# A three-stage recurrent and local-attention kernel on TensorE: state products in 32-column tiles, another start and other order strings

## The chip, the cores and the metric

One core of a Trainium2 chip runs the program. The metric is the time of one execution on the device in microseconds (us); three runs of the kernel before are at hand, and one more execution was profiled. TensorE (PE in the profile, PEld for its weight loads), VectorE (DVE), ScalarE (ACT), GpSimd (POOL) and SyncE (SP, which issues transfers) have queues of their own, each in order, and meet through semaphores.

## The reference, cut to what matters

The input is X of 4 x 1024 x 256. Everything is float32.

```python
# stage 1 on x = layernorm(X): 16 heads of width 16
Q, K, V = X @ q1.T, X @ k1.T, X               # (b, l, 16, 16)
W  = K[..., :, None] * V[..., None, :]        # one 16 x 16 state per head and token
G  = clip(sigmoid(X @ gw.T)); Gc = exp(clip(cumsum(log(G)))) + 1e-6
R  = silu(K @ sw.T)
O1 = einsum(Q, cumsum(W * R / Gc) * Gc)
E  = V[:, 1:] - O1[:, :-1]
K2 = sigmoid(X[:, :-1] @ k2.T / 16 * 0.02)
O2 = einsum(leaky(Q) , cumsum(K2 outer E))
x  = X + layernorm((O1 + O2) @ c_proj.T)
# stage 2 on layernorm(x): two layers, 8 heads of width 64
h  = shift_token(x); q, k, v = split(h @ wqkv)
q, k = rotary(l2norm(q) * qs), rotary(l2norm(k) * ks)
x  = x + local_attention(q, k, v, window 128) @ wo
x  = x + (a * gelu(g)) @ w2 + b2              # a, g from layernorm(shift_token(x)) @ w1
# end: x + layernorm(stage 2)
```

The two running sums over tokens (cumsum) are what the state tiles below hold from one chunk of 128 tokens to the next.

## The kernel before, in words

**Work and units.** Each of the four sequences is a unit (threads A, B, C, D are units 0 to 3) and is walked in 8 chunks of 128 tokens. A chunk goes through the stages of STAGES: ln0, xT, qT, kT, tok, s1a, s1b, cum, gcT, o1, shift, tok2, s2a, s2b, o2, cproj for stage 1, then for each of the two layers tab, h, v, qk, rot, qkT, sA, sB, p0 to p3, rdT, av, wo, xs, h2T, w1g, w1a, w1g2, w1a2, w2, and out. Each unit has tiles and two banks of PSUM of its own (psum[u], 1024 columns).

**Order.** Every engine has its own program. A stage function per engine yields after each turn, and walk() takes the turns of the four units in the order of a string in PERIOD, one letter a turn (TensorE 212 letters, VectorE 256, ScalarE 156, GpSimd 94, SyncE 41). BEGIN says at which turn and chunk each unit stands where the string starts. So the units are in different stages at any time, and the four strings and the starts were written out ahead. Two periods at the start and two at the end are unrolled, in which units without a chunk are left out; five turns of a loop lie between. Semaphores pe_done, act_done, dve_done and pool_done of each unit count the steps in the order of PE_STEPS and its like, and an engine waits for the count of the step that it needs.

**Stage 1 of a chunk.** Keys K (KT, transposed to Ktok) and values V are 128 tokens by 256. read_out (lines 684 and 690) adds to PSUM the part of the past, state times query, and the part within the chunk, masked scores times values: the latter in 32 passes of 32-column weights, each head pair j writing to the 32 partitions from j*PAIR (PAIR is 32). Then outer makes the state product of the chunk in the second bank: for each t of LT = 2 a matmul of k_tok (128 tokens x 128) with the values (128 x 128), line 698. Only the 16x16 blocks on the diagonal of each 128x128 are wanted. A float32 matmul is two passes in the trace, so outer is 4 passes. VectorE's grow_state then multiplies the 128x256 product out of PSUM by head1, a mask of 8 columns, into tmp (line 971, step dS1 or dS2) and adds it to the state S1 or S2 (line 977). tmp is KTf, the first half of the OWN slot of V. TensorE's tok2 waits for dS1, and cproj for dS2.

**GpSimd** does small work: rstd by a power (line 414), halo columns (418), gdot (431), gcb and Vu (451 and 455, which gcT and o1 on TensorE await), acc (459), bd2 (465), rnorm by a power (506), rdb (511), the bias row (525).

**ScalarE** copies out of PSUM and applies Exp (K2T, egate, eL, e0 to e3), Ln (lnG) and Gelu, all through the helper of line 537; the table loads are placed automatically.

**Start.** SyncE issues q1w, k1w, k2w, cw, gwb and swb (line 300, semaphore w_first), then its order string: rows of x (line 339), x1 (343), and at unit A's tab turn the table and all weights of the layers. GpSimd fills all constants and zero tiles (line 390), makes the masks (394, 405) and counts made2. TensorE and VectorE begin with a wait for all of made2 and w_first, GpSimd for w_first, ScalarE for made2.

## Time and profile before

| what | value |
|---|---|
| time before, median of 3 runs | 2076.86 us (2074.66 to 2077.59) |
| time of the profiled execution | 2074.95 us |
| span in the profile, first to last instruction | 2073.2 us |
| granted TensorE clock, mean | 0.984 |
| TensorE matmul busy | 1951.6 us |
| VectorE busy | 1599.4 us |
| ScalarE busy | 1004.6 us |
| GpSimd busy | 627.1 us |

The span is 1.75 us shorter than the execution's own time, which also holds what lies around the instructions. Busy time of TensorE counts the time in which at least one matmul runs; matmuls overlap, so the mean of one is longer than its share. VectorE's and GpSimd's times are those of their instructions. The rows further down are whole lines of the page and of answers to questions put to the trace; a line number there is one of the kernel before.

### The profile page before, as it was taken

The numbers are of one execution on the slowest core, as the hardware profiler recorded it, in microseconds if no ns is written. First come the engines' busy times: TensorE is split into PE (matmuls) and PEld (weight loads), VectorE is DVE, ScalarE is ACT, GpSimd is POOL, SyncE is SP. The second block draws the span as 40 slices with busy tenths as digits, with TensorE's granted clock in tenths as the row PEclk, the third lists the DMA queues.
The fourth block names the chain that finished last, engine by engine and source line by source line (L and its number), as shares of the span: only waits on it lengthen the run. The fifth ranks groups of instructions, "written<-read, shape, count | busy, mean of one in ns | idle before, by whom it ended". The sixth has DMA issues, their size and how long they took to land.

```text
span 2073.2 us, 44250 instructions
## 1 busy us (share of the span) xinstructions
PE 1951.6 (94%) x14464; PEld 1432.1 (69%) x14464; DVE 1599.4 (77%) x4864; ACT 1004.6 (48%) x2519; POOL 627.1 (30%) x896
## 2 busy tenths in 40 slices
PE   6999999999999999999999999999999999999996
PEld 4576765787667876577765777667776678766785
DVE  6976699577995679957799567996689866898664
ACT  2346344564355533555436454355543555535543
POOL 3432233222332223322233222432123322243220
PEclk9999999999999999999999999999999999999998
DMA  6010110010000100001000011000110001100010
GB/s 216 1 35 24 36 33 6 30 45 26 23 13 24 46 30 20 13 24 48 28 19 13 24 49 34 13 22 15 50 34 12 23 14 52 32 12 24 12 47 22
DMA packets 58756, 64.52 MB, mean 31 GB/s; under 512 B 15996, under 2 KB 41104, under 8 KB 58512
## 3 DMA queue, kind: packets, MB, share of 16 engines
q1 hardware_dynamic: 53904, 57.24, 8.4%
q10 hardware_dynamic: 4608, 4.20, 0.6%
q8 instruction: 133, 2.18, 0.4%
q14 instruction: 111, 0.91, 0.1%
HBM read 19.43 MB, written 4.19 MB: 11 GB/s over the span
## 4 chain that ended last, share of the span: by engine, by line
PE 43%; issue 26%; DVE 12%; POOL 8%; DMA 2%; SPq 1%; ACT 1%; POOLq 0%; DVEq 0%; ACTq 0%
PE psum L911 6%; PE psum L822 6%; PE psum L925 6%; PE psum L845 5%; PE psum L889 3%; PE psum L880 3%; PE psum L812 3%; PE psum L863 2%; DMA row<-X 2%; POOL zz L506 2%; PE psum L829 2%; POOL qT L511 1%; POOL rstd L414 1%; DVE big L964 1%; PE psum L917 1%
## 5 line engine op out<-in xcount | busy, mean ns | idle before, releaser
L414 POOL TENSOR_TENSOR rstd<-ve,mhalf 128x1 f32<-128x1 f32 x192 | 117.3, 611 | 695.6 <-DVE ve L956 375.9
L911 PE MATMUL psum<-hT,w 128*128 128x128 f32 x2560 | 324.8, 278 | 2.1 <-ACT hT L537 1.8
L911 PEld LDWEIGHTS psum<-hT,w 128*128 128x128 f32 x2560 | 304.4, 192 | 26.0 <-issue 20.9
L537 ACT ACTIVATE big<-big,gr 128x256 f32<-128x256 f32 (+1 forms) x512 | 294.1, 577 | 56.3 <-DVE gr L1144 56.0
L506 POOL TENSOR_TENSOR zz<-zz,mhalf 128x16 f32<-128x16 f32 x64 | 186.3, 2911 | 177.3 <-DVE zz L1098 177.3
L822 PE MATMUL psum<-wqkv,hT 128*128 128x512 f32 x512 | 232.5, 597 | 0.0
L1138 DVE CUSTOM_DVE_ANT_0 big<-psum,band 128x256 f32<-128x256 f32 (+1 forms) x512 | 187.1, 402 | 14.0 <-issue 13.3
L925 PE MATMUL psum<-w,big 128*128 128x256 f32 (+1 forms) x768 | 190.9, 391 | 0.8 <-DVE big L1197 0.8
L537 ACT ACTIVATE hT<-psum 128x256 f32<-128x256 f32 x128 | 49.2, 384 | 291.0 <-PE psum L803 127.3
L537 ACT ACTIVATE big<-psum 128x512 f32<-128x512 f32 (+2 forms) x192 | 136.0, 717 | 111.3 <-PE psum L822 108.6
L537 ACT ACTIVATE big<-psum,b1g 128x128 f32<-128x128 f32 (+1 forms) x384 | 111.8, 368 | 146.5 <-PE psum L911 93.8
L822 PEld LDWEIGHTS psum<-wqkv,hT 128*128 128x128 f32 x512 | 94.4, 190 | 119.6 <-issue 113.5
L1197 DVE SCALAR_TENSOR_TENSOR big<-psum,b1a,big 128x128 f32<-128x128 f32 (+1 forms) x384 | 115.9, 345 | 66.6 <-PE psum L911 48.0
L537 ACT ACTIVATE qT<-psum 128x512 f32<-128x512 f32 (+1 forms) x160 | 88.6, 554 | 158.7 <-PE psum L716 61.4
L925 PEld LDWEIGHTS psum<-w,big 128*128 128x128 f32 (+1 forms) x768 | 135.3, 189 | 42.1 <-issue 27.4
L845 PE MATMUL psum<-K,qT 64*128 64x256 f32 (+1 forms) x1024 | 142.4, 391 | 21.6 <-ACT K L537 15.6
L537 ACT ACT_TABLE_LOAD x119 | 152.7, 1283 | 13.4 <-PE psum L707 11.0
L964 DVE TENSOR_TENSOR big<-psum,tri 128x1024 f32<-128x1024 f32 x128 | 154.7, 1214 | 1.8 <-PE psum L676 1.1
L676 PE MATMUL psum<-big,V 64*128 64x512 f32 x512 | 141.5, 632 | 14.3 <-DVE big L964 7.9
L863 PE MATMUL psum<-ident,big 128*128 128x128 f32 x960 | 136.3, 277 | 2.0 <-DVE big L1154 1.4
L863 PEld LDWEIGHTS psum<-ident,big 128*128 128x128 f32 x960 | 107.6, 141 | 33.5 <-issue 20.8
L845 PEld LDWEIGHTS psum<-K,qT 64*128 64x128 f32 x1024 | 91.1, 187 | 53.1 <-issue 29.9
(140 smaller groups left out, 3683.4 us busy)
## 6 DMA issues: line engine op xcount, KB each, us to landing
K<-K SPq DMA_DIRECT2D x64, 256.0 KB, 2.4
V<-V SPq DMA_DIRECT2D x64, 256.0 KB, 2.5
K<-x SPq DMA_DIRECT2D x32, 128.0 KB, 2.1
x<-x SPq DMA_DIRECT2D x32, 128.0 KB, 2.4
out<-V ACTq DMA_DIRECT2D x32, 128.0 KB, 1.7
hT<-X SPq DMA_DIRECT2D x64, 56.0 KB, 1.9
wqkv<-wqkv SPq DMA_DIRECT2D x2, 1536.0 KB
w<-w SPq DMA_DIRECT2D x2, 1364.0 KB
```

What stands on the lines that cost most here:

```text
L414: g.tensor_tensor(rstd[u][:, :], ve[u][:, :], mhalf[:, 0:1], ALU.pow).then_inc(*I(u, name))
L506: g.tensor_tensor(rnorm[u][:, :], ssq[u][:, :], mhalf[:, :], ALU.pow).then_inc(*I(u, f"rnorm_{l}"))
L537: return nc.scalar.activation(out_, in_, func, **kw)
L676: ins = mm(psum[u][:, r * BANK:(r + 1) * BANK], k_rows[u][rows, t, :], sc[u][rows, BANK * t:BANK * (t + 1)], start=True, stop=True)
L822: ins = mm(S[:, n * BANK:(n + 1) * BANK], hT[u][:, k, 1 - k:1 - k + P], wqkv_s[l][:, k, n * INNER:(n + 1) * INNER], start=k == 0, stop=k = ...
L845: ins = mm(S[:, c0 + P * keys.start:c0 + P * keys.stop], qrT[u][rows, i, :], K[u][rows, slots, i, :], start=True, stop=True)
L863: ins = tr(S[:, c0:c0 + P], big[u][:, p0:p0 + P], ident[:, :])
L911: ins = mm(S[:, c + n * P:c + (n + 1) * P], w1_s[l][:, k, o + j * P:o + (j + 1) * P], hT[u][:, k, 1:P + 1], start=k == 0, stop=k == KD - 1)
L925: ins = mm(S[:, 0:D], big[u][0:m, 768 + j * P:768 + (j + 1) * P], w2_s[l][0:m, j, :], start=j == 0, stop=j == HT - 1)
L964: v.tensor_tensor(kept_scores(u, half).rearrange("p (h n) -> p h n", h=LPT), psum[u][:, :].rearrange("p (h n) -> p h n", h=LPT), tri[:, No ...
L1138: ins = v.tensor_tensor_reduce(big[u][:, 256 * h + P * keys.start:256 * h + P * keys.stop], S[:, c0 + P * keys.start:c0 + P * keys.stop], ...
L1197: ins = v.scalar_tensor_tensor(big[u][0:m, 768 + j * P:768 + (j + 1) * P], a, b1a[l][0:m, j:j + 1], big[u][0:m, j * P:(j + 1) * P], ALU.ad ...
```

## The change

- outer makes, for each t, four matmuls of 32 columns of k_tok with the 32 value columns of the same two heads, to partitions j*32 and columns t*32 of the bank: 8 matmuls for 2, and a product of 128x64 for 128x256.
- VectorE's part of the state update is a copy of these 128x64 into dS, in the part of K that Ktok held (own_heads). The rest goes to GpSimd (grow_state there): two instructions spread dS by head1 into KTf (E1 or E2), a third adds it to the state (S1 or S2). tmp of the last normalisation of stage 1 is hn. ScalarE's v turn of layer 0 also waits for S2.
- Start: the first rows of x of all four units are issued first, then q1w, k1w, k2w, the two gate weights on a semaphore of their own, then cw. VectorE fills band, VE, S1, S2 and row127 with zeros, GpSimd the rest. The waits at each engine's start go to the first reader: TensorE starts after one mask and waits for masks and weights in qT and for zeros in o1; VectorE waits for masks ahead of bd1 and for the gate weights ahead of rdot; GpSimd waits for gate weights at gdot and zeros at Vu.
- All five order strings and the starting points are others. GpSimd has 102 turns in a period, the other engines as many as before. In the new strings unit D leads, A and C follow, B is last; before, B led, with A and D near it and C last. At the beginning D's turns up to s1a on TensorE and A1a on VectorE come before any X of another unit.

```diff
-POOL_STEPS = ["XT_halo", "ln0_rstd", "gdot", "XT_keep", "O1_halo", "gcb", "Vu", "acc", "bd2", "O1_keep",
+POOL_STEPS = ["XT_halo", "ln0_rstd", "gdot", "XT_keep", "O1_halo", "gcb", "Vu", "acc", "bd2", "O1_keep", "E1", "S1", "E2", "S2",
...
 BEGIN = {
-    "pe": {"A": (52, 0), "B": (0, 1), "C": (39, 0), "D": (0, 1)},
-    "dve": {"A": (60, 0), "B": (2, 1), "C": (51, 0), "D": (62, 0)},
+    "pe": {"A": (0, 1), "B": (48, 0), "C": (0, 1), "D": (5, 1)},
+    "dve": {"A": (1, 1), "B": (58, 0), "C": (60, 0), "D": (9, 1)},
...
-        xin, dots, tmp, xo = K2tok, K2tok, KTf, K2Tf
+        xin, dots, xo = K2tok, K2tok, K2Tf
+        dS = [[b[:, i * LT * PAIR:(i + 1) * LT * PAIR] for b in Ktok] for i in range(2)]
...
-        gdot = gcb = OT = hn
+        gdot = gcb = OT = tmp = hn
...
-            for dst, w in ((q1w, q1T), (k1w, k1T), (k2w, k2T), (cw, cT)):
+            for u in range(UNITS):
+                load(xin[u], x[u * SEQ:u * SEQ + P, :], x_in[u])
+            for dst, w in ((q1w, q1T), (k1w, k1T), (k2w, k2T)):
                 load(dst[:, :, :], w.rearrange("(k p) n -> p k n", p=P), w_first)
-            load(gwb[:, :], gw.partition_broadcast(P), w_first)
-            load(swb[:, :], sw.partition_broadcast(P), w_first)
+            load(gwb[:, :], gw.partition_broadcast(P), gates_in)
+            load(swb[:, :], sw.partition_broadcast(P), gates_in)
+            load(cw[:, :, :], cT.rearrange("(k p) n -> p k n", p=P), w_first)
...
+            def grow_state(u, state, n):
+                pool.wait_ge(dve_done[u], at(dve_done, u, f"dS{n}"))
+                if n == 2:
+                    pool.wait_ge(pool_done[u], at(pool_done, u, "S1"))
+                spread = KTf[u].rearrange("p (t c a e) -> p t c a e", t=LT, c=LPT // 2, a=2)
+                for t in range(LT):
+                    ins = g.tensor_tensor(
+                        spread[:, t], dS[n - 1][u].rearrange("p (t a e) -> p t a e", t=LT, a=2)[
+                            :, t, None, :, :].to_broadcast([P, LPT // 2, 2, LD]),
+                        head1[:, :].rearrange("p (c a) -> p c a", a=2)[:, :, :, None].to_broadcast(
+                            [P, LPT // 2, 2, LD]), ALU.mult)
+                ins.then_inc(*I(u, f"E{n}"))
+                pool.wait_ge(pool_done[u], at(pool_done, u, f"E{n}"))
+                st = state[u][:, :, :].rearrange("p t n -> p (t n)")
+                g.tensor_tensor(st, st, KTf[u], ALU.add).then_inc(*I(u, f"S{n}"))
...
                     if l:
                         act.wait_ge(kv_kept[l - 1][u], prog.chunk[u] * KV_DMAS + KV_DMAS)
+                    else:
+                        act.wait_ge(pool_done[u], at(pool_done, u, "S2"))
...
                 for t in range(LT):
-                    ins = mm(psum[u][:, BANK + t * P:BANK + (t + 1) * P], k_tok[u][:, t * P:(t + 1) * P],
-                             values[u][:, t * LPT // 2:(t + 1) * LPT // 2, :, :], start=True, stop=True)
+                    for j in range(LPT // 2):
+                        ins = mm(psum[u][j * PAIR:(j + 1) * PAIR, BANK + t * PAIR:BANK + (t + 1) * PAIR],
+                                 k_tok[u][:, t * P + j * PAIR:t * P + (j + 1) * PAIR],
+                                 values[u][:, t * LPT // 2 + j, :, :], start=True, stop=True)
...
-            dve.wait_ge(made2, MADE2)
-            dve.wait_ge(w_first, W_FIRST)
+            v.memset(band[:], 0.0).then_inc(zeroed, 1)
+            for t in (*VE, *S1, *S2, *row127):
+                v.memset(t[:], 0.0).then_inc(zeroed, 1)
...
-            def grow_state(u, state, n):
-
-                ds = psum[u][:, BANK:BANK + D].rearrange("p (t h e) -> p t h e", t=LT, h=LPT)
-                v.tensor_tensor(tmp[u].rearrange("p (t h e) -> p t h e", t=LT, h=LPT), ds,
-                                head1[:, None, :, None].to_broadcast([P, LT, LPT, LD]),
-                                ALU.mult).then_inc(*I(u, f"dS{n}"))
-                dve.wait_ge(dve_done[u], at(dve_done, u, f"dS{n}"))
-
-                st = state[u][:, :, :].rearrange("p t n -> p (t n)")
-                v.tensor_tensor(st, st, tmp[u], ALU.add).then_inc(*I(u, f"S{n}"))
+            def own_heads(u, n):
+
+                ds = psum[u][:, BANK:BANK + LT * PAIR]
+                v.tensor_copy(dS[n - 1][u], ds).then_inc(*I(u, f"dS{n}"))
```

## Rows read from the trace of the kernel before

**Rows 1.** The page: busy us (share of the span) and instructions of an engine.
```profile
PE 1951.6 (94%) x14464; PEld 1432.1 (69%) x14464; DVE 1599.4 (77%) x4864; ACT 1004.6 (48%) x2519; POOL 627.1 (30%) x896
```

**Rows 2.** Busy time by stretches, one loop turn: PE, PEld, DVE, ACT, POOL, clock, DMA.
```profile
982.35:1238.52 256.17, 244.25 (x1838) 179.54 (x1835) 201.73 (x608) 126.85 (x315) 77.38 (x106) 0.99 0.08 27
```

**Rows 3.** The same view, three parts of that turn.
```profile
1002.35:1022.35 20.00, 16.53 (x114) 12.76 (x114) 14.04 (x63) 10.22 (x29) 4.17 (x10) 1.00 0.06 18
1022.35:1122.35 100.00, 93.63 (x744) 62.42 (x743) 95.73 (x238) 43.35 (x98) 36.74 (x58) 0.98 0.06 18
1122.35:1238.52 116.17, 114.29 (x862) 88.93 (x861) 77.45 (x274) 67.05 (x173) 29.54 (x33) 1.00 0.11 36
```

**Rows 4.** Waits of 1002 to 1052: us in total, times, longest.
```profile
DVE X L961 <- issue: 2.9, 1, 2.9
...
PE psum L707 <- DVE X L961: 2.6, 1, 2.6
```

**Rows 5.** Busy by stretch, VectorE alone: line 977, then line 971.
```profile
1022.35:1122.35 100.00, 3.34 (x8) 0.98 0.06 18
...
1022.35:1122.35 100.00, 3.25 (x8) 0.98 0.06 18
```

**Rows 6.** Groups of instructions by shape: busy us, mean ns | idle before.
```profile
L537 ACT ACT_TABLE_LOAD x119 | 152.7, 1283 | 13.4 <-PE psum L707 11.0
...
L465 POOL TENSOR_TENSOR big<-qT,head 128x512 f32<-128x512 f32 x64 | 65.6, 1047 | 47.6 <-PE psum L698 47.6
...
L525 POOL TENSOR_TENSOR X<-X,b2b 128x256 f32<-128x256 f32 x64 | 51.1, 799 | 137.2 <-DMA row<-X 126.9 <-DVE hn L1185 8.9 <-issue 1.4
...
L977 DVE TENSOR_TENSOR S<-S,V 128x256 f32<-128x256 f32 x64 | 32.7, 510 | 2.2
...
L971 DVE TENSOR_TENSOR V<-psum,head 128x256 f32<-128x256 f32 x64 | 26.0, 407 | 0.0
...
L961 DVE TENSOR_SCALAR X<-K,mv,rstd 128x256 f32<-128x256 f32 x32 | 21.3, 665 | 1.0 <-POOL rstd L414 0.7
...
L1031 DVE TENSOR_SCALAR gc<-psum 128x16 f32<-128x16 f32 x32 | 5.2, 161 | 0.0
```

**Rows 7.** Timeline from 50 to 52: start, us, instruction.
```profile
50.40 2.23 POOL L465 TENSOR_TENSOR big<-qT,head 128x512 f32<-128x512 f32 x2 [6.12 <-PE psum L698]
...
51.83 0.82 DVE L1033 TENSOR_SCALAR gc<-gc 128x16 f32<-128x16 f32 x1
```

**Rows 8.** Line 977 alone: shortest, median and longest in ns.
```profile
L977 DVE TENSOR_TENSOR S<-S,V x64: 424/425/1081, 44.7 to 1889.9; 128x256 f32<-128x256 f32 x64
```

**Rows 9.** Timeline from 58 to 61, TensorE and its loads.
```profile
58.66 0.81 PEld L690 LDWEIGHTS psum<-big,VE 128*32 128x32 f32 x32
58.66 1.08 PE L690 MATMUL psum<-big,VE 128*32 128x128 f32 x32
...
59.67 0.52 PEld L698 LDWEIGHTS psum<-VE,K 128*128 128x128 f32 x4 [0.20 <-issue]
...
60.31 0.30 PEld L676 LDWEIGHTS psum<-big,V 64*128 64x128 f32 x4
```

**Rows 10.** Timeline from 8 to 19, the start.
```profile
8.12 0.43 DVE L951 BATCH_NORM_STATS2 st<-K 128x6 f32<-128x256 f32 x1 [8.12 <-POOL head L405]
...
10.24 0.66 PE L707 MATMUL psum<-ident,X 128*128 128x128 f32 x2 [10.24 <-DVE X L961]
...
12.72 2.09 PE L716 MATMUL psum<-hT,q1w 128*128 128x129 f32 x8 [1.82 <-ACT hT L537]
...
18.02 0.63 PE L707 MATMUL psum<-ident,X 128*128 128x128 f32 x2
```

**Rows 11.** Transfers by line: KB each, median us from issue to landing.
```profile
cw<-cT SPq DMA_DIRECT2D x1, 256.0 KB, 3.7
```

**Rows 12.** Busy time by stretches, the end of the program.
```profile
2037.11:2073.20 36.09, 19.69 (x123) 16.08 (x122) 10.08 (x33) 6.45 (x16) 3.40 (x5) 0.82 0.08 28
2055.96:2073.20 17.24, 10.48 (x60) 8.97 (x60) 3.85 (x13) 3.01 (x7) 0.55 (x1) 0.80 0.03 9
```

74 lines of the change are left out of this document (48 added, 26 removed), and 8 rows, old and new, of tables (BEGIN, DVE_STEPS).

## The prediction

> **What bounds the kernel now.** I read the page first. TensorE is busy 1951.6 of 2073.2 us and VectorE 1599.4, while ScalarE and GpSimd are half idle or more [rows 1]. A share over the whole span hides where the 121.6 us without TensorE lie, so next came the busy time by stretches. One turn of the loop takes 256.17 us (six more stretches cut in the same way take 253.4 to 257.9), with TensorE busy for 244.25 and VectorE for 201.73 [rows 2]: 11.9 us without TensorE. Cut finer, most of that turn falls into three parts [rows 3]: 20 us around the loop's end, where TensorE lacks 3.5 us; 100 us in which VectorE is busy 95.73 and TensorE lacks 6.4; and 116 us in which TensorE is busy 114.29 and VectorE only 77.45. So VectorE sets the pace in the middle part and TensorE in the last. In the waits around the loop's end VectorE sits 2.9 us before an instruction that nothing the profile shows holds back, and TensorE then waits 2.6 us for that result [rows 4]; I read this as the price of the loop's end, and nothing in the edit takes it away.
>
> The middle part is also where the edited work lies. All eight masked reads of the state product (line 971) and all eight state sums (line 977) of a turn lie in those 100 us: 3.25 and 3.34 us of VectorE [rows 5]. What VectorE gives up there is given up while it is the bound.
>
> **The state update, VectorE's side.** Removed per update: 407 ns (line 971) and 510 ns (line 977) [rows 6]. Added: a plain copy of 128x64 out of PSUM. The trace has no such copy; from PSUM, 16 columns take 161 ns (line 1031) and 256 take 407 [rows 6], so 64 columns lie between, by a straight line 161 + 48 x (407 - 161) / 240 = 210 ns. In the middle part of a turn: 3.25 + 3.34 - 8 x 0.21 = 4.9 us less, 39 us over 8 turns. With a copy of 161 ns it is 42, with one of 407 it is 27. TensorE's tok2 and cproj, which wait for the copy, are freed 0.2 us sooner; that is in the same relief and not counted again.
>
> **GpSimd's side.** Each update now gives it two spreads of 128 elements and one sum of 256. Its line 465, with broadcast inputs, takes 1047 ns for 512 elements, and line 525, with plain ones, 799 for 256 [rows 6]. A spread is then between a quarter of the first and half of the second, 0.26 to 0.40 us; I take 0.40, as short instructions carry a fixed part, and 0.80 for the sum. 2 x 0.40 + 0.80 = 1.6 us, 102 us over 64 updates, on an engine that is busy 36.7 of the 100 us in the middle part [rows 3]; it would be busy about 50. That is cover, but the queue is in order. In the new order unit D's E1/S1 turn stands straight ahead of A's gcb/Vu turn, for which TensorE waits in gcT and o1. S1 and S2 themselves are read a chunk later. ScalarE's v turn gets a new wait for S2; in the new string of GpSimd the E2/S2 turn of a unit stands ahead of its two rstd turns, which v needs anyway, so I cost this wait at nothing and the queue as rival 3.
>
> More work on GpSimd also lengthens VectorE's. An instruction of line 1033 that takes 0.82 us for 16 columns begins inside a 2.23 us pair of GpSimd's line 465 [rows 7]. Line 977 takes 424 ns at the least [rows 8] and 510 in the mean, line 961 (X from K) 665 for 256 columns against 407 for line 971 [rows 6]: 64 x 0.086 + 32 x 0.258 = 13.8 us. I double it for the other forms, 28 us against 627.1 us of GpSimd, so 4.5% at the least; much of GpSimd's time is in the power forms of one or 16 columns, so I take twice the share, 9% of 102 = 9 us given back, from nothing to 18. The Trainium skill (SBUF — State Buffer, Who interferes with whom) has it that a VectorE instruction with two SBUF inputs, or in a two-port mode, and a GpSimd one that reads SBUF block each other for a whole instruction; the trace agrees for line 1033. If by that rule each spread and each sum held up one VectorE instruction for its whole length, all 102 us would come back.
>
> **The state product, TensorE's side.** Before, a product is 4 passes with 128 moving columns, and the next stage starts 0.64 us after the product [rows 9]. A gap of 0.20 us without a load stands ahead of the product; I take one of the same size behind it, which leaves 0.44 for the passes. After, it is 8 matmuls in 16 passes with 32-column weights and 32 moving columns. The nearest row is line 690 just ahead of it: 32 passes with 32-column weights and 128 moving columns, from 58.66 to 59.67, 31.6 ns each; its loads alone end after 0.81 us, 25 ns each [rows 9]. So 16 passes take 0.40 to 0.51 us. I take 0.51: +0.07 x 64 = +4 us, from -3 to +4. If the narrow passes went at the pace of the four wide ones, 0.11 each, 16 would take 1.76 and the 64 products 84 us more; line 690 is the nearer row, so that is a rival and no term. The Trainium skill (TensorEngine Tiling (Array Packing), Instruction Overhead) speaks against the edit: about 60 cycles for every matmul, so that one moving column costs as much as 60, and no tiling of an already small dimension. By it 16 passes cost 25 ns each, an estimate of 0.40 us, which is no loss.
>
> **The order of ScalarE.** All five order strings are new. Reading ScalarE's over the whole program and counting where the function table must change (Exp for K2T, egate, eL and e0 to e3; Ln for lnG; Gelu) gives 119 for the old string, and the trace has 119 table loads of 1283 ns [rows 6]. The new string gives 151: 32 x 1.28 = 41 us more of ScalarE, which is busy 48% [rows 1]. Where TensorE has other units' work they are hidden. None on the path costs 0, all of them 41; I take a quarter, +10. The Trainium skill (ScalarE: Activation LUTs, What ACT_TABLE_LOAD costs) gives about 1283 ns and a drain of about 1380 ns for each switch. By its sum of 2.66 us the 32 loads would be 85 us of ScalarE and a quarter of them 21.
>
> **The start.** VectorE's first statistics start at 8.12, right after GpSimd's last mask, TensorE's first transpose at 10.24 and its first product at 12.72 [rows 10]. After the edit x is the first transfer, issued at 0.8; were it as slow as cw's 3.7 us [rows 11], it lands at 4.5. VectorE first fills 15 tiles with 4224 columns. By line 1031 and line 971, 1 ns a column (246 ns for 240), and 60 to 160 ns fixed, that is 5.2 to 6.7 us, from 0.8 on; a faster form for fills would halve it. So the statistics start at about 6.0 to 7.5, with fast fills at 4.5. I take 6.5: 1.6 us sooner. cw is now the tenth issue, about 0.5 us apart, so near 5.3, and with 3.7 lands at 9.0; qT would come at 11.1, so this wait is hidden, and so are the gate weights, issued earlier. The layers' weights are issued about 1 us later and are first read behind a whole stage 1: hidden. But the new order runs D alone up to its A1b before VectorE gives A its X, where A's transpose followed B's by 7.8 us [rows 10]. D will be ahead of where B was, A behind where A was. I take -1 for the start, from -3 to +5.
>
> **The end.** In the old order unit C runs its last 14 TensorE turns alone: from 2037.11 on TensorE is busy 19.69 of 36.09 us. The new order leaves unit B five turns alone, w1g to w2 of layer 1; the old C's take 17.24 us with 10.48 busy [rows 12]. Idle 6.8 instead of 16.4, 9.6 less; the turns before have thin cover too, so I take -7, from 0 to -10.
>
> **Sum.** VectorE -39 + 9, TensorE +4, ScalarE +10, start -1, end -7: -24. The profiled execution took 2074.95 us (span 2073.2); 2074.95 - 24 = 2051. The median shown is 2076.86, 1.9 above the profiled one, so 2053 in its terms. What a new order of VectorE and TensorE does besides has no row. By the strings TensorE started A, D and C 7, 14 and 51 of its 212 turns behind B, and now starts A, C and B 31, 35 and 64 behind D. That is more even, and for it I go 3 us below the sum, a choice and no working: 2050.
>
> **Rivals.** (1) The slack of the full stretch goes: all 6.4 us that TensorE lacks in the middle part vanish in 8 turns, -51, with -8 and +4: 2022. For it: VectorE has 38 us free in the last part, which a more even stagger can use. Against: the loop's end stays. (2) VectorE's relief is hidden, TensorE being busy 93.6 of 100 there: only start, end and the +4 remain, 2073. Against: TensorE has gaps in that part, and VectorE hardly any. (3) Slower: GpSimd's queue becomes the late one. If the 1.6 us turn stands ahead of awaited work for half of the 64 updates, +51 on the sum: 2104; it decides from (24 + 4) / 1.6 = 18 updates on. For it: gcb, Vu and the rstd turns queue behind it. Against: GpSimd is idle 63% of the middle part. (4) Slower as well: the table loads come fully onto the path, +31 more, 2084. (5) Narrow passes at the wide ones' pace: +80, 2133, against line 690.
>
> **Chances.** Forecast (2034 to 2064) 0.43; rival 1 and what lies below 2034 0.15; rival 2 (2065 to 2081) 0.22, of which 0.08 is within 0.2%; rivals 3, 4 and 5 0.20 (0.12, 0.06, 0.02). A measurement of this kernel tells about 0.2%, 4 us, from no change. Faster 0.43 + 0.15 + 0.14 = 0.72, same 0.08, slower 0.20. The range 2017 to 2085 reaches from just past rival 1 to just past rival 4 and leaves out 0.05 below and 0.14 above; the likeliest case's own is 2034 to 2064.
>
> **What would show it.** On GpSimd a sum of 0.8 us and spreads of 0.4; VectorE's copy near 0.2 and VectorE about 30 us less in total; 1024 narrow passes and 0.5 us from the product's start to its end; 151 table loads; a turn of the loop near 253.5; first statistics near 6.5. Wrong would be: TensorE waiting for gcb, Vu or rstd (rival 3), or for activations behind a table load (4), or VectorE's full stretch no shorter (2).

## The result, and the profile after

The changed kernel takes 2064.3 us (median of 4 runs, 2060.2 to 2065.8) against 2076.8 for the kernel before; the ratio is 0.9943, 95% interval 0.9924 to 0.9962. That is 12 us faster (0.6%), where 27 had been forecast. The profiled execution has a span of 2063.5 us. All times that follow are given in the same way: a ratio to the kernel before, measured on the same chip, and the microseconds that it makes of 2076.9. A single profiled execution can lie up to 5 us from its kernel's median.

The page of the changed kernel, against [rows 1]:

```profile
PE 1934.5 (94%) x15232; PEld 1429.1 (69%) x15232; DVE 1576.6 (76%) x4815; ACT 1044.2 (51%) x2551; POOL 725.2 (35%) x1073
```

TensorE has 768 more passes and is busy 17 us less. VectorE is busy 23 us less, GpSimd 98 more, ScalarE 40 more. TensorE's time without work has grown, though, from 121.6 to 129.0 us. The groups of instructions by shape say which terms came as forecast (busy us, mean ns):

```profile
L569 ACT ACT_TABLE_LOAD x151 | 193.7, 1283 | 35.0 <-issue 24.2 <-DVE mv L994 4.9 <-DVE st L991 2.0
L429 POOL TENSOR_TENSOR V<-K,head 128x128 f32<-128x128 f32 x128 | 49.1, 403 | 7.8 <-DVE K L1011 7.7
L437 POOL TENSOR_TENSOR S<-S,V 128x256 f32<-128x256 f32 x64 | 47.7, 745 | 5.0
...
L731 PE MATMUL psum<-VE,K 128*32 128x32 f32 x1024 | 20.4, 199 | 0.0
...
L1011 DVE COPY K<-psum 128x64 f32<-128x64 f32 x64 | 13.0, 213 | 0.0
```

The copy (213 ns, forecast 210), the spread (403, forecast 400), the sum (745, forecast 800) and the 151 table loads [rows 6] are where they were expected. The product is not. The same place as in [rows 9], in the timeline of TensorE (start, us, instruction):

```profile
36.28 1.08 PE L722 MATMUL psum<-big,VE 128*32 128x128 f32 x32
37.18 0.31 PE L731 MATMUL psum<-VE,K 128*32 128x32 f32 x16
37.42 0.44 PE L773 MATMUL psum<-ident,V 128*128 128x128 f32 x2
```

From the first of the 32 passes of the read-out to the next stage it was 60.31 - 58.66 = 1.65 us; now it is 37.42 - 36.28 = 1.14. Here that is 0.51 us less, 33 us if it were so at all 64 products, where the forecast had the product cost 4 more. The two places have different next stages, so the trace was also summed over all 64, from the read-out's first pass to the start of the next stage: 108.3 us before, 78.1 now, 30 us less. The 16 narrow passes take 0.31 us, and the gap of 0.20 us ahead of the product is gone: it stood where 32-column weights gave way to 128-column ones, and now both stages have 32-column weights.

The start, against [rows 10]:

```profile
0.98 0.38 DVE L975 MEMSET band<- 128x384 f32 x1 [0.98 <-PEq L1265]
1.39 1.60 DVE L977 MEMSET VE<- 128x384 f32 x4
2.99 2.19 DVE L977 MEMSET S<- 128x256 f32 x8
...
5.38 0.37 DVE L991 BATCH_NORM_STATS2 st<-K 128x6 f32<-128x256 f32 x1
...
7.46 0.66 PE L741 MATMUL psum<-ident,X 128*128 128x128 f32 x2 [7.46 <-DVE X L1001]
...
9.35 2.06 PE L753 MATMUL psum<-hT,q1w 128*128 128x129 f32 x8 [1.23 <-DMA cw<-cT]
```

The statistics start at 5.38 (forecast 6.5, was 8.12), the first transpose at 7.46, and then TensorE waits 1.2 us for the last weights. The first product starts 3.4 us sooner than in [rows 10].

Three parts of one turn of the loop, cut to answer [rows 3]: the loop's end, the stretch with VectorE nearly full, and the rest (us, busy time of PE, PEld, DVE, ACT, POOL, then the granted clock):

```profile
1025.31:1045.31 20.00, 16.04 (x157) 13.79 (x157) 14.33 (x36) 8.95 (x23) 6.98 (x15) 0.91 0.15 44
1045.31:1130.00 84.69, 77.10 (x693) 49.23 (x692) 78.03 (x227) 37.32 (x93) 45.13 (x70) 0.96 0.02 5
1130.00:1281.48 151.48, 149.33 (x1080) 116.49 (x1079) 105.02 (x339) 85.66 (x205) 38.23 (x46) 1.00 0.11 36
```

The three cuts together were given the length of the turn of [rows 2], 256.17 us, so they do not measure the turn. From store to store of the leading unit this turn takes 256.76 us (990.68 to 1247.44) and the one before took 256.17 (1006.33 to 1262.50). The seven turns behind the first store take 1792.2 us against 1785.3: nothing was gained over them, and 7 us were lost. TensorE lacks 4.0, 7.6 and 2.2 us in the three parts. The figures to notice are those of the granted clock, 0.91 and 0.96. [Rows 3] had 1.00 and 0.98, but the fall of the clock at the loop's end begins there at 1022.2, where the first cut ends, and counts in the second. By the granted clock in the trace that turn had this one fall to 1.2 GHz, of 3.4 us. This turn has three, at 1031.2, 1058.5 and 1113.1. In the waits of one turn the longest was not there before (us in total, times, longest):

```profile
PE psum L902 <- DVE gr L1176: 3.7, 1, 3.7
PE psum L792 <- DVE big L1004: 3.0, 3, 2.0
PE psum L799 <- POOL hn L476: 1.9, 1, 1.9
```

Line 902 transposes the attention weights of unit D in layer 0; it waits for the last of D's maxima from VectorE (line 1176). Between that one and the maxima ahead of it, VectorE's order string has two turns of other units: line 1098 for B, in stage 1, and line 1155, the sum of C's rotation in layer 0.

```profile
1110.48 0.41 DVE L1098 TENSOR_TENSOR VE<-psum,X 128x256 f32<-128x256 f32 x1
1110.82 1.81 DVE L1155 TENSOR_TENSOR big<-big 128x1024 f32<-128x1024 f32 x1
1112.56 0.41 DVE L1176 CUSTOM_DVE_ANT_0 big<-psum,band 128x256 f32<-128x256 f32 x1
```

What lies around this wait comes back below.

### The profile page after: what moved, and what is told of

The parts are those of the page before. It is cut to its first block, busy times and chain, and to the rows that moved or that the text cites. A ratio compares the mean times of both kernels' runs of the same rounds, so it can differ in the third digit from the quotient of the medians.

```text
span 2063.5 us, 45739 instructions
## 1 busy us (share of the span) xinstructions
PE 1934.5 (94%) x15232; PEld 1429.1 (69%) x15232; DVE 1576.6 (76%) x4815; ACT 1044.2 (51%) x2551; POOL 725.2 (35%) x1073
## 4 chain that ended last, share of the span: by engine, by line
PE 56%; DVE 21%; issue 15%; POOL 5%; ACT 1%; DVEq 0%; POOLq 0%; DMA 0%; SPq 0%
PE psum L950 10%; PE psum L964 6%; PE psum L902 5%; PE psum L861 5%; PE psum L928 4%; PE psum L919 4%; PE psum L884 4%; PE psum L851 3%; DVE big L1004 2%; DVE zz L1133 2%; PE psum L708 2%; DVE big L1155 2%; DVE big L1149 2%; PE psum L868 2%; PE psum L722 2%
## 5 line engine op out<-in xcount | busy, mean ns | idle before, releaser
L421 POOL TENSOR_TENSOR rstd<-ve,mhalf 128x1 f32<-128x1 f32 x192 | 112.4, 586 | 627.5 <-DVE ve L1218 376.6
L950 PEld LDWEIGHTS psum<-hT,w 128*128 128x128 f32 x2560 | 304.7, 193 | 29.5 <-issue 25.5
L569 ACT ACT_TABLE_LOAD x151 | 193.7, 1283 | 35.0 <-issue 24.2
L964 PE MATMUL psum<-w,big 128*128 128x256 f32 (+1 forms) x768 | 196.0, 397 | 3.3 <-DVE big L1235 3.3
L902 PE MATMUL psum<-ident,big 128*128 128x128 f32 x960 | 139.6, 283 | 31.2 <-DVE gr L1176 30.5
L1192 DVE COPY big<-psum 128x512 f32<-128x512 f32 (+1 forms) x128 | 83.8, 654 | 107.3 <-PE psum L902 107.1
L708 PE MATMUL psum<-big,V 64*128 64x512 f32 x512 | 147.4, 670 | 9.2 <-DVE big L1004 7.4
L543 POOL TENSOR_TENSOR qT<-gr,ones 128x512 f32<-128x512 f32 x64 | 74.0, 1156 | 214.7 <-DVE gr L1196 214.7
```

The source lines that it names most:

```text
L421: g.tensor_tensor(rstd[u][:, :], ve[u][:, :], mhalf[:, 0:1], ALU.pow).then_inc(*I(u, name))
L569: return nc.scalar.activation(out_, in_, func, **kw)
L708: ins = mm(psum[u][:, r * BANK:(r + 1) * BANK], k_rows[u][rows, t, :], sc[u][rows, BANK * t:BANK * (t + 1)], start=True, stop=True)
L902: ins = tr(S[:, c0:c0 + P], big[u][:, p0:p0 + P], ident[:, :])
L950: ins = mm(S[:, c + n * P:c + (n + 1) * P], w1_s[l][:, k, o + j * P:o + (j + 1) * P], hT[u][:, k, 1:P + 1], start=k == 0, stop=k == KD - 1)
L964: ins = mm(S[:, 0:D], big[u][0:m, 768 + j * P:768 + (j + 1) * P], w2_s[l][0:m, j, :], start=j == 0, stop=j == HT - 1)
```

## The experiments

Eighteen runs were made, the last of them the changed kernel once more. First the two halves of the change: its operations, and its order strings.

**1. The old operations in the new order.** All of the diff's edits are undone but the strings (the two turns of GpSimd that only the new operations have are left out).

```diff
 # operations, start and waits of the kernel before; PERIOD and BEGIN of the changed one
-    "act": "BCCCBBBAACAACBAABDDD...
+    "act": "BACBDAACAACCDACCCACD...
```

> The kernel before with the order strings and starting points of the changed kernel, GpSimd's without the two state turns. TensorE and VectorE still have the old work (some 32 us of TensorE and 30 of VectorE more than the changed kernel). Theory A (the new order costs in each loop turn what the lighter operations save): slower than before, 2080 to 2095 us, turn of the loop 259 or more. Theory B (the lighter operations lie off the path in either order, the ends alone bring the gain): 2062 to 2070, turn of the loop near 257. Either way the start and the end should be some 10 us shorter than before.

Measured: ratio 1.0166 [1.0149, 1.0183], 34 us slower than before. Theory A held in its direction, and the loss is larger than it said.

**2. The new operations in the old order.** The other half (GpSimd's two new turns of a unit stand behind its O1_keep and ahead of its lnc_rstd).

```diff
 # operations, start and waits of the changed kernel; PERIOD and BEGIN of the one before
-    "act": "BACBDAACAACCDACCCACD...
+    "act": "BCCCBBBAACAACBAABDDD...
```

> The changed kernel with the order strings and starting points of the kernel before, GpSimd's with E1/S1 right behind O1_keep and E2/S2 right ahead of lnc_rstd. Theory A: the operations' gain shows, 2040 to 2055 us, turn of the loop 252 to 254. Theory B: 2068 to 2077, turn of the loop 256 to 257.

Measured: 0.9878 [0.9861, 0.9894], 25 us faster than before, and 14 us faster than the changed kernel (10 by the medians). So the operations give in sum what the forecast said of them (39 - 9 - 4 = 26), though not term by term, as experiments 9 and 13 show, and the new order takes half of it back. A turn inside the loop still takes about 255.8 us, not the 252 to 254 expected. By the times of the stores (the leading unit's, turn by turn) the new order has its first chunk out 12 us sooner (226.2 against 238.2), loses 18 us over the seven turns that follow (1792.2 against 1774.2), and ends alike: 45.1 us behind the leader's last store in both.

**3 and 4. Both kernels with the loop written out.** No turn of the program changes its place.

```diff
-            for c in range(-ahead[0], first_full):
-                period(c)
-            with eng.Fori(first_full, last_full + 1) as c:
-                period(c, number=False)
-            for c in range(last_full + 1, STEPS - ahead[1]):
+            for c in range(-ahead[0], STEPS - ahead[1]):
                 period(c)
```

> The changed kernel with its five loop turns written out, nothing else. In its trace VectorE stands 3.8 us and ScalarE 6.1 us at a loop's end before instructions that nothing holds back, and the turns outside the loop are some 3 us shorter than those in it (253.8 against 256.8). If the loop's end is on the path: 5 x 3 = 15 us less, 2045 to 2052. Rival: the stall is the fetching of code, which straight code has as well: 2060 to 2068.

> The kernel before with its five loop turns written out. VectorE's stall there is 2.9 us. If the loop's end costs more where the new order puts it (theory C, a part of the lost gain), this kernel gains less than the changed one does from the same edit: 8 to 13 us, 2064 to 2069, against 15 to 25. If the ends cost alike, both gain the same 13 to 16 us.

Measured: the changed kernel 0.9838 [0.9821, 0.9854], the kernel before 0.9845 [0.9829, 0.9861]. The loop costs the first 22 us and the second 32. The theory that the loop's end costs more in the new order is refuted. With the loop written out the whole change is worth 1 to 2 us (medians 2046.6 and 2044.3, and the intervals overlap), so some 10 of the changed kernel's 12 us are a cheaper loop's end. In the changed kernel's timeline at the loop's end ScalarE and VectorE stand still with nothing that holds them back:

```profile
1027.73 1.28 ACT L569 ACT_TABLE_LOAD   x1 [6.08 <-issue]
...
1028.21 0.42 DVE L1243 TENSOR_TENSOR X<-X,psum 128x256 f32<-128x256 f32 x1 [3.78 <-issue]
```

The Trainium skill (Runtime: NRT & Kernel Launch, Instruction fetch mechanics) has it that a taken branch to a target outside the two pages of instructions at hand forces a fetch before execution goes on, and that kernels prefer full unrolling where possible. Both written-out kernels are faster, by 22 and 32 us, which agrees; that it is the fetching which costs them, no run here shows.

**5. The wide product back in the changed kernel.** This takes TensorE's part out of the new operations.

```diff
-                    for j in range(LPT // 2):
-                        ins = mm(psum[u][j * PAIR:(j + 1) * PAIR, ...], k_tok[u][...PAIR columns], values[u][:, one pair])
+                    ins = mm(psum[u][:, BANK + t * P:BANK + (t + 1) * P], k_tok[u][:, t * P:(t + 1) * P],
+                             values[u][:, t * LPT // 2:(t + 1) * LPT // 2, :, :], start=True, stop=True)
```

> The changed kernel with the old product on TensorE: 4 wide passes of 128 moving columns in place of 16 narrow ones; VectorE copies only the first 64 columns of what it gives, so the state's values are wrong, the copy as long as before. Theory: most of what the new operations save is TensorE's 0.50 us an update (0.84 us from the gap ahead of the product to the next stage before, 0.34 after), and it lies on the path: 64 x 0.50 = 32 us back, 2096. Rival: VectorE's relief makes the gain and TensorE has slack for its own 0.50: 0 to +10, 2064 to 2074.

Measured: 1.0029 [1.0020, 1.0039], 18 us slower than the changed kernel, between the theory and its rival. Summed over the 64 products as above, the trace has 110.7 us in place of 78.1, 33 more, so about half of TensorE's saving lies on the path.

**6 and 7. No changes of ScalarE's table,** in the new order and in the old.

```diff
-                    A(logG[u][:, :], gr[u][:, 0:LH], ACT.Ln)...
+                    A(logG[u][:, :], gr[u][:, 0:LH], ACT.Exp)...
-                        ins = A(big[u][0:m, j * P:(j + 1) * P], S[0:m, n * P:(n + 1) * P], ACT.Gelu,
+                        ins = A(big[u][0:m, j * P:(j + 1) * P], S[0:m, n * P:(n + 1) * P], ACT.Exp,
```

> The changed kernel with Ln and Gelu replaced by Exp, so that ScalarE never changes its function table (values wrong). Theory: the 32 further table loads of the new order (1.28 us each) cost 2.6 us a turn of the loop, 18 in all, so that the changed kernel gains at least 18 us more from this edit than the new operations in the old order do. Rival: the order itself costs it, and both gain alike, within 6 us of one another.

> The new operations in the old order, with Ln and Gelu replaced by Exp (values wrong): 119 table loads gone instead of 151. Theory (table loads make the new order slower): this kernel gains little, 0 to 20 us on 2054, and the changed kernel's gap to it closes from 10 us to under 3. Rival (the order itself): the gap stays at 7 to 12 us.

Measured: 0.9946 [0.9930, 0.9963] and 0.9903 [0.9884, 0.9923]. ScalarE's busy time falls from 1044.2 to 850.9 us in the changed kernel, and the time does not move (0.9943 before the edit, and 0.9878 in the old order, where nothing is gained either). All 151 table loads, 194 us, are hidden, and the forecast's fourth rival and its term of +10 fall with that. The rival of this experiment held: the gap between the orders stays, at 9 us.

**8. The new operations in the old order, loop written out.** The edit of experiment 3 made in the kernel of experiment 2.

> The new operations in the old order, with the loop over the middle chunks written out. Theory: the price of the loop's end belongs to the order (31 us in the kernel before, 20 in the changed one), so this order gives back 31: 2054 - 31 = 2023. Rival: what the new operations gain in the old order, they gain by covering part of the loop's end (before unrolled is 2047 and after unrolled 2044, hardly apart): 2035 to 2045.

Measured: 0.9779 [0.9762, 0.9795], median 2028.4 us, 46 us faster than before and 34 faster than the changed kernel. Of the kernels here that compute the reference it is the fastest. The loop's end costs this kernel 21 us, and not the 31 of the theory: with the new operations it costs 21 to 22 us in either order, with the old ones 32. So some 11 of the 25 us that the operations give in the old order are a cheaper loop's end, and 14 remain without a loop. The experiment also shows what the order costs without a loop. First its own busy times on the page, then those of the changed kernel written out (experiment 3), each execution's total line:

```profile
PE 1907.9 (94%) x15232; PEld 1405.7 (69%) x15232; DVE 1567.0 (77%) x4815; ACT 1004.0 (50%) x2519; POOL 720.4 (36%) x1073
```

```profile
PE 1926.8 (94%) x15232; PEld 1426.0 (70%) x15232; DVE 1571.7 (77%) x4815; ACT 1043.2 (51%) x2551; POOL 724.5 (35%) x1073
```

The spans are 2023.8 and 2042.2 us, so TensorE is without work for 115.9 and 115.4 us: the same. The whole 18.4 us between the spans is in TensorE's busy time, which is 18.9 us longer for the same 15232 passes. The mean granted clock is 0.993 in the old order and 0.979 in the new one: 0.007 x 2023.8 = 14 us against 0.021 x 2042.2 = 43 us of full speed missing, part of it in stretches in which TensorE is idle anyway. Between 50 and 1990 us the clock falls to 1.2 GHz once in the old order and 21 times in the new one.

**9. The narrow product alone, in the kernel before.** The edit of experiment 5 the other way round.

```diff
-                    ins = mm(psum[u][:, BANK + t * P:BANK + (t + 1) * P], ...)
+                    for j in range(LPT // 2):
+                        ins = mm(psum[u][j * PAIR:(j + 1) * PAIR, BANK + t * PAIR:BANK + (t + 1) * PAIR], ...)
```

> The kernel before with the narrow product alone: 8 matmuls of 32 columns in 16 passes. VectorE still reads all 256 columns with the mask, part of them stale, and GpSimd has nothing new (values wrong). Theory (TensorE's saving counts by itself, as the 17 us of putting the wide product back into the changed kernel suggest): 2077 - 17 = 2060, with 2045 if all of the 32 us counted. Rival (VectorE's relief is what makes the gain, and the two only count together): 2070 to 2077.

Measured: 0.9894 [0.9877, 0.9910], 22 us faster. The sum over the 64 products falls from 108.3 to 79.7 us, so 22 of 29 us lie on the path.

**10. GpSimd's new work cut to one column in the changed kernel.**

```diff
-                spread = KTf[u].rearrange("p (t c a e) -> p t c a e", t=LT, c=LPT // 2, a=2)
-                for t in range(LT):
-                    ins = g.tensor_tensor(spread[:, t], dS[n - 1][u]..., head1[:, :]..., ALU.mult)
-                ins.then_inc(*I(u, f"E{n}"))
+                g.tensor_tensor(KTf[u][:, 0:1], dS[n - 1][u][:, 0:1], ones[:, 0:1], ALU.mult).then_inc(*I(u, f"E{n}"))
...
-                g.tensor_tensor(st, st, KTf[u], ALU.add).then_inc(*I(u, f"S{n}"))
+                g.tensor_tensor(st, st, KTf[u][:, 0:1], ALU.add).then_inc(*I(u, f"S{n}"))
```

> The changed kernel with GpSimd's spreads and its sum cut to one column, order and waits unchanged (state not kept, values wrong). What GpSimd's 102 us of new work costs others goes: by the forecast 9 us of contention, so 2055; if its queue were late for awaited work, as the forecast's third rival had it, 20 us or more, 2044 or less; if both are hidden, 2064.

Measured: 0.9917 [0.9900, 0.9934], 5 us less than the changed kernel by the ratios, 7 by the medians. VectorE is busy 1570.4 us in place of 1576.6, 6 us less. The gain is as large as the shortening of VectorE's instructions, which the forecast had at 9, from 0 to 18. TensorE's wait for gcb, the sign of a late queue, stays: 12.7 us in 8 waits, where the changed kernel has 12.3 and the kernel of experiment 1, without any of the new work, 11.3. That wait belongs to the order, not to GpSimd's new work.

**11. The start alone, in the kernel before.**

```diff
+            for u in range(UNITS):
+                load(xin[u], x[u * SEQ:u * SEQ + P, :], x_in[u])
...
+            v.memset(band[:], 0.0).then_inc(zeroed, 1)
+            for t in (*VE, *S1, *S2, *row127):
+                v.memset(t[:], 0.0).then_inc(zeroed, 1)
```

> The kernel before with the changes of the start alone: first tokens loaded ahead of the weights, zero fills by VectorE, waits moved to where they are read. By the forecast -1 us in the new order; here, in the old order, its gain is the first transpose's 10.24 - 7.46 = 2.8 us less what cw, now last, adds. Theory: -1 to -4 us (2073 to 2076). Rival: nothing, cw's wait takes it back.

Measured: 1.0009 [1.0000, 1.0019], 2 us slower, from 0 to 4. Nothing is gained. The first store comes 5 us sooner (239.5 against 244.9), and the last one does not (2070.3 against 2070.4). That start is given back is shown; at which wait is not.

**12. Four of TensorE's turns exchanged in the changed kernel,** to fill the 3.7 us ahead of line 902.

```diff
 # "pe": order of TensorE's turns around D's p0 and p1 of layer 0
-    ...BBADBABDDBACBDD...
+    ...BBADBABBADDCBDD...
```

> The changed kernel with four neighbouring turns of TensorE exchanged: B's s2a and A's sB of layer 0 now go ahead of D's p0 and p1 of layer 0, ahead of which TensorE stood idle 3.7 us in each turn of the loop, with the clock at its lower level in the same stretch. Theory (the gap and the clock's fall behind it are the price of the new order): 2.9 us of work fill the gap and the clock stays up: 3 to 5 us less a turn, 2030 to 2044. Rival (VectorE sets the pace there, the gap only moves to the next wait): 2058 to 2070.

Measured: 0.9979 [0.9969, 0.9988], 7 us slower than the changed kernel. The wait did not go, it split, as the waits of 1050 to 1130 show (us in total, times, longest):

```profile
PE psum L884 <- DVE gr L1176: 2.7, 1, 2.7
PE psum L708 <- POOL big L492: 2.0, 1, 2.0
PE psum L964 <- DVE big L1235: 1.9, 1, 1.9
```

Two of them wait for VectorE and one for GpSimd. TensorE's time without work rises from 129.0 to 133.0 us, and the clock still falls 20 times between 50 and 1990 us, 21 times before the exchange. The rival held in kind, and the time was a little worse than either forecast.

**13 to 16. Where the relief of VectorE went, and what the orders do with more of it.** The edit of experiment 5 (wide product) and that of experiment 10 (GpSimd's work cut) made in the kernel of experiment 2; and VectorE's mask of the decay products halved, in both orders:

```diff
+                w = LPT if prog.first[u] else LPT // 2
-                v.tensor_tensor(kept_scores(u, half)..., psum[u][:, :]..., tri[:, None, :].to_broadcast([P, LPT, P]), ALU.mult)
+                v.tensor_tensor(kept_scores(u, half)...[:, 0:w, :], psum[u][:, :]...[:, 0:w, :],
+                                tri[:, None, :].to_broadcast([P, w, P]), ALU.mult)
```

> All new operations in the old order except the narrow product: VectorE's relief, GpSimd's new work and the start, with TensorE's wide product (VectorE copies the first 64 columns of it, values wrong). The narrow product alone took 22 us off the kernel before, the new operations together 24. Theory (VectorE's relief is hidden or given back): 2071 to 2077. Rival (it is worth something by itself, and the two gains overlap): 2060 to 2068.

> The new operations in the old order, with GpSimd's spreads and sum cut to one column (state not kept, values wrong). In the new order that edit gave 7 us. Theory (GpSimd's work costs by contention and the depth of its queue, whatever the order): 2054 - 7 = 2047. Rival (the price hangs on the new order's string of GpSimd): 2052 to 2056.

> The new operations in the old order, with VectorE's mask of the decay products cut from 1024 to 512 columns in all chunks but the first (values wrong): about 0.5 us less in each of 16 masks a turn, 8 us of VectorE a turn, all in the stretch where it is busy 95%. Theory (that stretch is bound by VectorE, as the forecast took it): TensorE's slack of 6.4 us a turn there goes, 30 to 45 us in all, 2010 to 2025. Rival (VectorE's relief is hidden, as the narrow product's run suggests): less than 12 us, 2042 to 2054.

> The changed kernel with the same cut of VectorE's mask. Theory for the new order's price: it puts three units side by side in the stage that VectorE sets the pace of, so that TensorE's gaps and the falls of its clock come from there; then this cut gives it at least 10 us more than it gives the old order, and the two orders end level. Rival (the price is in the order of TensorE's own turns): both gain alike, within 5 us, and the gap of 10 us stays.

Measured, with experiments 1, 2, 5, 9 and the kernels compared (ratio, interval, us against before):

```
                                      old order                     new order
old operations                        1                             1.0166 [1.0149, 1.0183]  +34
narrow product alone                  0.9894 [0.9877, 0.9910] -22   -
the rest alone (wide product)         0.9924 [0.9901, 0.9948] -16   1.0029 [1.0020, 1.0039]   +6
both (all new operations)             0.9878 [0.9861, 0.9894] -25   0.9943 [0.9924, 0.9962]  -12
both, GpSimd's work cut               0.9829 [0.9808, 0.9850] -36   0.9917 [0.9900, 0.9934]  -17
both, VectorE's mask halved           0.9810 [0.9788, 0.9832] -40   0.9789 [0.9766, 0.9812]  -44
```

VectorE's relief is worth 16 us by itself in the old order, with GpSimd's price inside. Beside the narrow product it adds 3, no more than the intervals allow. Experiment 13 came out below both its theory and its rival (2058.9 us), and experiment 14 below its theory (2038.4). Cutting GpSimd's work there gives 10 us by the ratios (16 by the medians), and VectorE's busy time falls from 1574.0 to 1560.5. So the relief is real: VectorE is busy 39 us less (1599.4 - 1560.5), although the fills of the start add 4, so that the update itself is relieved of 43, where the forecast worked out 39. GpSimd's work gives 13.5 us of it back.

The last line is the clearest on the order. The same cut of VectorE gives 14 us in the old order, between the theory of experiment 15 and its rival, and 32 in the new one, and then the two orders end level, as the theory of experiment 16 had it. The new order, then, hangs on VectorE more than the old one: experiments 1 and 5 say the same, since what is worth 16 us in the old order is worth 28 in the new. It does not hang on the 3.7 us wait alone: TensorE's waits at line 902 come to 30.3 us in experiment 16 and to 30.5 in the changed kernel. What the cut wins lies elsewhere: all of TensorE's time without work falls from 129.0 to 117.0 us, and the clock falls 13 times in place of 21.

**17 and 18. Work without use in TensorE's gap,** and the changed kernel once more beside it.

```diff
                     i = int(s[1])
+                    if u == 3 and i == 0 and l == 0 and not prog.first[u]:
+                        pe.wait_ge(act_done[1], at(act_done, 1, "K2tok"))
+                        for _ in range(22):
+                            tr(psum[1][:, BANK:BANK + P], ident[:, :], ident[:, :])
                     pe.wait_ge(act_done[u], at(act_done, u, f"e{i}_{l}"))
```

> The changed kernel with 22 transposes without use, 3 us together, put ahead of D's p0 of layer 0 in every chunk but the first: TensorE otherwise stands idle there for 3.7 us, and its clock is at its lower level for the 3.4 us behind. Theory (the clock's fall is a price of its own, paid for the idle stretch): the clock stays up at that place, 1.7 us less in each of 7 chunks, up to 12 us in all, 2052 to 2060, though nothing else has changed. Rival (the clock falls anyway, or VectorE sets the pace behind the gap too): 2062 to 2067.

> The changed kernel once more, as the base of after_fill on the same chip: 2060 to 2066 by its first timing.

Measured: 2052.6 us (2051.8 to 2054.5) against 2064.4 for the changed kernel on the same chip; 0.9899 [0.9884, 0.9914] against 0.9946 [0.9932, 0.9960]. With 154 transposes more that nobody reads, a wait for the bank that they write, and nothing else altered, the kernel is 10 to 12 us faster. The changed kernel around the wait, by the timeline of TensorE and then busy time by stretches of 1 us (the clock is the third figure from the end):

```profile
1109.23 0.44 PE L773 MATMUL psum<-ident,V 128*128 128x128 f32 x2
1113.38 1.97 PE L902 MATMUL psum<-ident,big 128*128 128x128 f32 x8 [3.71 <-DVE gr L1176]
```

```profile
1112.00:1113.00 1.00, 0.00 (x0) 0.00 (x0) 1.00 (x5) 1.00 (x5) 1.00 (x3) 1.00 0.00 0
1113.00:1114.00 1.00, 0.62 (x3) 0.62 (x4) 0.91 (x6) 1.00 (x3) 0.92 (x3) 0.56 0.00 0
1114.00:1115.00 1.00, 1.00 (x7) 0.95 (x5) 0.91 (x7) 1.00 (x5) 0.20 (x1) 0.50 0.10 25
1115.00:1116.00 1.00, 1.00 (x4) 0.51 (x4) 0.94 (x6) 1.00 (x4) 0.00 (x0) 0.50 0.00 0
1116.00:1117.00 1.00, 1.00 (x6) 0.46 (x4) 0.43 (x2) 0.48 (x2) 0.00 (x0) 0.73 0.00 0
1117.00:1118.00 1.00, 1.00 (x12) 0.62 (x9) 0.94 (x1) 0.00 (x0) 0.00 (x0) 1.00 0.00 0
```

The filled kernel at the same place, in the timeline and in one stretch behind the wait:

```profile
1103.26 0.44 PE L773 MATMUL psum<-ident,V 128*128 128x128 f32 x2
1104.17 2.62 PE L894 MATMUL psum<-ident 128*128 128x128 f32 x22 [0.48 <-ACT K L569]
1107.41 1.09 PE L906 MATMUL psum<-ident,big 128*128 128x128 f32 x8 [0.61 <-DVE gr L1180]
```

```profile
1107.00:1111.00 4.00, 3.59 (x24) 2.27 (x25) 3.75 (x19) 3.51 (x12) 1.15 (x3) 1.00 0.01 2
```

The unit's turn comes no sooner after the stage ahead of it (4.15 us from start to start in both), since VectorE sets it. But the eight transposes take 1.09 us instead of 1.97. Unfilled, the clock goes to 1.2 GHz at 1113.1, at the end of the idle stretch, stays there for 3.4 us and costs 1.7; seven turns make 12. (In this execution two of the seven lasted 6.8 us.) The busy times say the same. The filled kernel's TensorE is busy 1941.5 us, of which the useless transposes are 7 x 2.62 = 18.3, so the same useful passes take 1923 us in place of 1934.5. Its time without useful work, 108.4 + 18.3 = 126.7 us, is near the 129.0 of the changed kernel. The Trainium skill (TensorE: Matmul & The Clock Gate, HAM oscillation — how this bites in real kernels) reckons the penalty of a lower clock as its time multiplied by 1 - 1.2/2.4. By that, as an estimate, 3.4 us cost 1.7 and seven of them 12. The runs agree, with 10 to 12 us measured.

How often the granted clock fell to 1.2 GHz between 50 and 1990 us, and for how long, in the profiled execution of each kernel:

```
                                              falls   us at 1.2 GHz
kernel before                                    11      41
changed kernel                                   21      89
changed kernel, gap filled                       14      55
changed kernel, TensorE's turns exchanged        20     102
changed kernel, loop written out                 21      75
changed kernel, VectorE's mask halved            13      51
new operations, old order                         9      41
new operations, old order, loop written out       1       3
new operations, old order, mask halved            8      31
```

The filling took away the seven falls at line 902 and left the others, about two a turn: one near the place of the loop's end, one 20 to 30 us behind it. No run fills a gap of the old order, so whether useless passes would help there too is open.

## Why the prediction was wrong, step by step

The forecast saw how the engines' busy times would change, apart from the product's, but it failed at the order strings, and its sum for the operations came out by luck. Point by point:

- **The new order, -1 in all (start -1, table loads +10, end -7, "more even" -3): this step failed.** It measures +14 (0.9878 to 0.9943; 10 by the medians), and the 15 us between these are the whole miss, since the operations, with the start's edits in them, came to 25 for 26. What was read as a more even stagger (31, 35 and 64 turns behind D in place of 7, 14 and 51 behind B) puts A and C side by side. While D is in its attention, A and C are at the rotation and the first masks of layer 0 and B in stage 1, and all four need VectorE. TensorE then runs dry for 3.7 us in each turn, and its clock is at 1.2 GHz for 3.4 us from there on. Taking away those falls alone gives 10 to 12 us (experiment 17). The order has two more falls a turn, about three in all where the old order has about one. The forecast looked at the clock only as a number beside a stretch, and had no price for its falls.
- **ScalarE's table loads, +10, rival 4.** The count (151) and the length (1283 ns) were right. The step that failed is the quarter of them on the path: the price is nothing (experiments 6 and 7).
- **The end, -7.** Between the two orders it is 0, and against the kernel before, whose last part took 43.0 us (2030.18 to 2073.2), it is +2. Behind the leader's last store TensorE is busy 37.1 us in the new order and 28.7 in the old, but the stretch takes 45.06 and 45.08 us, as these rows of busy time by stretches show, first of the changed kernel, then of experiment 2:

```profile
2018.44:2063.50 45.06, 37.09 (x294) 30.93 (x294) 22.13 (x87) 17.06 (x46) 6.35 (x10) 0.98 0.12 41
```

```profile
2012.42:2057.50 45.08, 28.71 (x158) 22.37 (x156) 14.96 (x59) 12.09 (x31) 3.94 (x6) 0.77 0.08 26
```

  The end is less idle, as forecast, because more work stands in it (294 passes against 158); that is not the same as shorter.
- **The start, -1.** In the old order it is +2, from 0 to +4 (experiment 11). What the new order wins in the first chunk (12 us) it loses in the turns behind.
- **The state product, +4, from -3 to +4: mis-sized, and outside its bounds.** It is -22 by itself. Two errors: 16 narrow passes were taken at the 25 to 32 ns of wide-moving neighbours, and take 19 (0.31 us / 16); and the gaps were taken to stay, where the one of 0.20 us ahead of the product went. Of the 29 us that TensorE saves in the old order 22 lie on the path, of the 33 in the new one 18. The Trainium skill (TensorEngine Tiling (Array Packing), Instruction Overhead), with about 60 cycles for every matmul, gave an estimate of 25 ns a pass and 0.40 us a product; the trace has 19 ns and 0.31 us, and the measurement decides.
- **VectorE's relief, -39 + 9.** The busy time is nearly right: 43 us less in the update, and 6 (new order) to 13.5 (old order) given back with GpSimd's work (forecast 9, from 0 to 18, and far from the 102 of every spread and sum holding up an instruction of VectorE). But it does not count in full: 16 us alone, and 3 beside the narrow product, so the second rival ("relief is hidden") holds in part. The forecast's sum for the operations, 26, was met by 25 only because two errors cancel, -22 for +4 and -3 for -30.
- **GpSimd's queue, rival 3.** It did not come: all of the new work costs 5 us in the changed kernel. TensorE does wait for gcb, 12.3 us in all, as the forecast had it for a late queue, but it waits as long without the new work (experiments 1 and 10).
- **The loop's end, 2.9 + 2.6 us a turn.** It was seen, but it is a little dearer than the two waits in [rows 4]: 32 us in all, 6.4 for each of five turns. And "nothing in the edit takes it away" was wrong: with the new operations it costs 21 to 22 us.

What stays open: why the gains of the product and of the relief overlap by 13 us in the old order. In the profiled executions the mean clock is 0.988 with the relief alone and 0.982 with both, and TensorE's busy time falls by 9.9 us (1939.5 to 1929.6) where the product's own falls by 25.5 (45.7 to 20.2). That could be the clock again, but the second of these is the slowest of its four executions, and the other three have 0.984 to 0.988. No run holds the clock fixed to show it. Open as well is what makes the two other falls of each turn in the new order, and why the loop's end is cheaper with the new operations.

## What to carry to other kernels

Judge a new order of work by the longest stretch in which TensorE has none, and by the granted clock in slices of 1 us behind it, not by how even the starts of the units look: such a stretch can be paid twice, once for itself and once for the slow microseconds behind. Count the falls of the clock in a turn before and after. Price a narrower matmul by the gaps around it as well as by its passes, and test the parts of a change one at a time and together, since two gains on neighbouring engines can overlap, and two errors of a sum can cancel. Where an order leaves a gap that can't be filled with useful work, useless work may pay: here it won 10 to 12 us, when exchanging useful turns had lost 7.

## What was not expected of the hardware

- TensorE's clock fell at the end of a wait of 3.7 us and stayed at its lower level for 3.4 us (twice for 6.8), in every turn at that place. Useless transposes kept it at 1.00 there and made the kernel 10 to 12 us faster.
- With the same operations and the loop written out, the clock fell once in 1940 us with one order of the turns and 21 times with another, and that is the whole difference of 18 us between their spans: TensorE's time without work was 115.9 and 115.4 us.
- A pass with 32-column weights and 32 moving columns costs 19 ns in a run of 16, and the gap of 0.20 us ahead of a product was gone when its weights had the shape of those ahead.
- GpSimd's spreads and sums (49.1 + 47.7 us in the changed kernel, 53.3 + 48.8 in the old order) lengthened VectorE's busy time by 6 us in the new order and by 13.5 in the old.
- The ends of a loop of five turns cost 21 to 32 us in a kernel of 2070, with ScalarE still for 6.1 us and VectorE for 3.8 at one of them.
